# Expert weights split once, kept in DRAM and streamed through two slots; the up product in three split passes

**Profiler page.** How to read it: one execution, slowest core, us unless ns; L and a number is a source line. 1 busy time by engine, 2 the same in 40 slices (tenths; PEclk the granted TensorE clock), 3 DMA queues, 4 the chain that set the end, 5 groups by cost and what they waited for, 6 DMA issues and landing times. The chain is left out here.

```text
span 1890.2 us, 33640 instructions
## 1 busy us (share of the span) xinstructions
PE 1673.1 (89%) x9112; PEld 1259.1 (67%) x9113; DVE 1289.4 (68%) x2938; ACT 795.8 (42%) x1620; POOL 679.8 (36%) x788
## 2 busy tenths in 40 slices
PE   3789999999944999999993799999984799999997
PEld 3678878887733666666662688888873466666664
DVE  6368988888867666666664477777768566666664
ACT  2378888888731222222221444444431222222221
POOL 2223333233300555555552421211210355555554
PEclk9999999999955999999997899999995899999999
DMA  4000101010055232322325001100016123233232
GB/s 147 1 1 7 45 23 33 22 44 22 11 167 195 43 50 46 47 48 45 51 45 158 27 29 39 39 22 22 22 34 231 35 45 48 48 47 49 45 50 35
DMA packets 80312, 100.06 MB, mean 53 GB/s; under 512 B 18160, under 2 KB 71664, under 8 KB 79760
## 3 DMA queue, kind: packets, MB, share of 16 engines
q0 software_dynamic: 27408, 38.22, 12.7%
q1 hardware_dynamic: 49968, 56.11, 8.9%
q10 hardware_dynamic: 2896, 5.24, 0.8%
HBM read 63.50 MB, written 36.05 MB: 53 GB/s over the span
## 5 line engine op out<-in xcount | busy, mean ns | idle before, releaser
L642 PE MATMUL BK<-W,KEEP 128*128 x1136 | 545.8, 604 | 2.4 <-ACT KEEP L668 2.4
L642 PEld LDWEIGHTS BK<-W,KEEP 128*128 128x128 f32 x1136 | 195.9, 192 | 152.8 <-issue 146.9
L677 ACT ACTIVATE HIDDEN_HI<-BK 128x512 fp32r<-128x512 f32 x142 | 84.8, 597 | 469.1 <-PE BK L652 469.1
L234 PE MATMUL BK<-W_HI,HIDDEN_HI 128*128 x568 | 171.9, 303 | 3.3 <-DVE HIDDEN_LO L742 3.3
L609 POOL COPY IDC<-IDX 128x1 int32 (+1 forms) x142 | 104.0, 732 | 168.3 <-SPq L146 149.2
L236 PE MATMUL BK<-W_HI,HIDDEN_LO 128*128 x568 | 159.8, 281 | 0.0
L235 PE MATMUL BK<-W_LO,HIDDEN_HI 128*128 x568 | 159.4, 281 | 0.0
L611 POOL DMA_INDIRECT KEEP<-xn_dram,IDC x142 | 143.3, 1009 | 41.1 <-POOL IDC L609 41.1
L684 DVE COPY GATE<-KEEP 128x1 f32 x142 | 21.8, 154 | 191.7 <-PE BK L642 191.7
L975 DVE SCALAR_TENSOR_TENSOR PHASE<-PHASE 128x256 f32<-128x256 f32 x288 | 124.9, 500 | 38.0 <-ACT PHASE L1331 38.0
L693 DVE TENSOR_TENSOR KEEP<-BK,X 128x512 f32<-128x512 f32 x142 | 98.3, 692 | 70.1 <-PE BK L642 70.1
(11 more groups left out here) (296 smaller groups left out, 4396.3 us busy)
## 6 DMA issues: line engine op xcount, KB each, us to landing
W<-in_w SPq DMA_DIRECT2D x9, 1024.0 KB, 11.0
PHASE<-in_w SPq DMA_DIRECT2D x2, 4096.0 KB, 14.7
X<-in_b SPq DMA_DIRECT2D x2, 4096.0 KB, 24.1
X<-in_u SPq DMA_DIRECT2D x2, 2048.0 KB, 12.4
acc_dram<-X SPq DMA_DIRECT2D x16, 256.0 KB, 2.5
xn_dram<-W SPq DMA_DIRECT2D x16, 256.0 KB, 2.2
X<-acc_dram SPq DMA_DIRECT2D x16, 256.0 KB, 5.8
out<-X SPq DMA_DIRECT2D x16, 256.0 KB, 2.1
```

Source lines behind the costliest of these rows:

```text
L234: pe.matmul(out, hi, w_hi, start=start, stop=False)
L642: i = eng.matmul(BK[2 * p + n][:, :], XTF[:, p, k, :], W1v[:, ds(e, 1), k, n * HF:(n + 1) * HF], start=k == 0, stop=k == KD - 1)
L677: eng.activation(HTH[:, p], BK[5][:, :], ACT.Copy).then_inc(r["hth"], 1)
```

**Starting point.**

- median of 3 runs: 1886.95 us
- the profiled execution's own time: 1891.96 us
- span of the profile: 1890.2 us
- TensorE busy: 1673.1 us, 89%
- VectorE busy: 1289.4 us, 68%
- ScalarE busy: 795.8 us, 42%
- GpSimd busy: 679.8 us, 36%
- granted clock, whole span: 0.945
- 0 to 505 us (mixer): TensorE busy, clock: 435.36 us, 0.99
- 505 to 600 us (end of the mixer, router): 52.22 us, 0.59
- 600 to 1005 us (experts, first round): 398.82 us, 0.99
- 1005 to 1480 us (attention, router): 388.92 us, 0.89
- 1480 to 1890 us (experts, second round): 397.79 us, 0.99

**Task.**

```python
x = x + mixer(layernorm(x))
x = x + ffn(layernorm(x))
x = x + attention(layernorm(x))
x = x + ffn(layernorm(x))

def ffn(x):
    scores = x @ Wr.T + br                                # 8 experts
    w = softmax(scores)
    idx = top_k(scores + biases, 2)
    val = w[idx] / sum(w[idx])
    h = einsum('md,ndh->nmh', x, Wl1) + bl1               # up: 256 -> 1024
    a, b = h[..., :512], h[..., 512:]
    y = einsum('nmh,nhd->nmd', silu(a) * b, Wl2) + bl2    # down: 512 -> 256
    return einsum('mn,nmd->md', ew(idx, val), y)
```

**Patch.** The expert weights are no longer kept in SBUF as they come. During mixer chunks 3 to 14 they are loaded in 24 pieces of 128 x 1024, split into a high part (ScalarE, a copy to fp32r) and a low part (GpSimd, the difference), and stored to a DRAM tensor in blocks of 512 columns, up and down weights of an expert together (3 MB). In the expert rounds two slots of SBUF hold the split weights of two experts; when the last tile of an expert is through, the weights of the next but one are loaded into its slot. The up product is then three matmuls for each of the two halves of D, as the down product is, and the gathered rows are split too (ScalarE high, VectorE low). The transposes of tile t+2 go ahead of the second up pass, and TensorE's register reads and the waits for the next tile stand between matmuls of the up and down products. The splitting of the down weights in the router stage falls away. In the mixer the residual is read again from DRAM, since its tile holds the pieces to be split.

```diff
+        RING = rounded("RING", "W1", 0, 2 * EW).rearrange("p (s n) -> p s n", s=2)
-            for i in range(4):
-                act.activation(W2HI[:, w2_part(i)], W2[:, w2_part(i)], ACT.Copy).then_inc(R[f]["w2_hi"], 1)
...
-                dve.tensor_tensor(W2LO[:, w2_part(i)], W2[:, w2_part(i)], W2HI[:, w2_part(i)].bitcast(f32), ALU.subtract)
+        def ring_load(sp, n):
+            sp.dma_start(in_parts(RING[:, n % 2].bitcast(f32)), w_split[n % E].rearrange("j p n -> p j n")).then_inc(ring_loaded[n % 2], 16)
+        def ring_here(sp, n):
+            sp.wait_ge(ring_loaded[n % 2], 16 * (n // 2 + 1))
+            sp.sem_inc(weights_here, 1)
+        def ring_rest(sp, f):
+            for e in range(2, E):
+                sp.wait_ge(R[f]["y"], sp.value_load(ENDS[0:1, e - 2:e - 1], min_val=1, max_val=SLOTS_T))
+                ring_load(sp, f * E + e)
+                ring_here(sp, f * E + e)
...
+            def next_slot(p):
+                eng.reg_alu(raised, coming, E * f + 1, ALU.add)
+                eng.reg_alu(awaited, raised, 1, ALU.max)
+                eng.reg_alu(up_slot[p], coming, 1, ALU.bitwise_and)
...
-            def pe_up(t, p, n):
+            def pe_up(t, p, n, between={}):
+                s = slot(up_slot[p])
                 if n == 0:
-                    take_expert(p)
-                e = expert(p)
-                if n == 0:
-                    eng.wait_ge(r["xt"], t + 1)
-                need(eng, r["hb" if n else "ha"], t - 1)
+                    eng.wait_ge(weights_here, awaited)
+                else:
+                    need(eng, r["hb"], t - 1)
                 for k in range(KD):
-                    i = eng.matmul(BK[2 * p + n][:, :], XTF[:, p, k, :],
-                                   W1v[:, ds(e, 1), k, n * HF:(n + 1) * HF], start=k == 0, stop=k == KD - 1)
+                    ...
+                    eng.matmul(out, XFH[:, p, x], hi, start=k == 0, stop=False)
+                    if k == 0 and n in between:
+                        between[n]()
+                    eng.matmul(out, XFH[:, p, x], lo, start=False, stop=False)
+                    if k == 1 and n and 2 in between:
+                        between[2]()
+                    i = eng.matmul(out, XFL[:, p, x], hi, start=False, stop=k == KD - 1)
...
+            def dve_xt(t, p):
+                need(eng, r["up1"], t - 1)
+                eng.wait_ge(r["xth"], t + 1)
+                eng.tensor_tensor(XFL[:, p], BK[4][:, 0:D], XFH[:, p].bitcast(f32), ALU.subtract).then_inc(r["xt"], 1)
...
                     if eng_name == "pe":
...
                         if there(t + 1):
-                            pe_up(t + 1, o, 0)
+                            pe_up(t + 1, o, 0, parts)
                         pe_hidden(t, p)
-                        if there(t + 1):
-                            pe_up(t + 1, o, 1)
                         if there(t + 2):
                             pe_transpose(t + 2, h + 1, p)
-                        pe_down(t, p)
+                        if there(t + 1):
+                            pe_up(t + 1, o, 1, parts)
...
+                        pe_down(t, p, not there(t + 2))
...
+            for c in range(NC + 3):
+                n = c - 3
+                if 0 <= n < UNITS:
+                    store_split(n, 0)
+                if n >= 0:
+                    store_rows(n)
+                if 0 <= n < UNITS:
+                    next_raw(n, 0)
+                if 1 <= c <= NC:
+                    sp.wait_ge(M["sum"], c)
+                    if c < NC:
+                        load_sum(c)
+                    store_sum(c - 1)
+                if 0 <= n < UNITS:
+                    store_split(n, 1)
+                    next_raw(n, 1)
...
+                    act.activation(RAWHI[:, h], RAW[:, h], ACT.Copy).then_inc(M["w_hi"], 1)
...
+                    ins = pool.tensor_tensor(RAWLO[:, h, x], RAW[:, h, x], RAWHI[:, h, x].bitcast(f32), ALU.subtract)
```

More of the change, by code:

```diff
@@ L87, in hybrid_block @@
         IDC = sb("IDC", 4, i32)
+        ENDS = sb("ENDS", E, i32)
         PHASE = sb("PHASE", 18848)
@@ L149, in hybrid_block @@
         dve_step, act_step, pool_step, pe_step = sem("dve_step"), sem("act_step"), sem("pool_step"), sem("pe_step")
-        loaded_small, loaded_w1, loaded_b = sem("loaded_small"), sem("loaded_w1"), sem("loaded_b")
-        loaded_w2 = [sem(f"loaded_w2_{f}") for f in range(2)]
+        loaded_small, loaded_b = sem("loaded_small"), sem("loaded_b")
+        ring_loaded, weights_here = [sem(f"ring_loaded{s}") for s in range(2)], sem("weights_here")
+        raw_loaded, split_stored = ([sem(f"{n}{h}") for h in range(2)] for n in ("raw_loaded", "split_stored"))
         loaded_x = [sem(f"loaded_x{b}") for b in range(2)]
@@ L156, in hybrid_block @@
         acc_dram = nc.dram_tensor("acc_dram", [NTOK + P, D], f32, kind="Internal").ap()
+        EW = 2 * (KD * 2 * HF + KF * D)
+        w_split = nc.dram_tensor("w_split", [E, EW // HF, P, HF], f32, kind="Internal").ap()
+        in_parts = lambda ap: ap.rearrange("p (j n) -> p j n", n=HF)
         take = carve(PHASE)
@@ L201, in hybrid_block @@
         XNT1 = STATS[:, 32:32 + P]
+        XRES = X[:, 0:2 * D].rearrange("p (b d) -> p b d", b=2)
+        HALF = 1024
+        RAW = X[:, 2 * D:2 * D + 2 * HALF].rearrange("p (h n) -> p h n", h=2)
+        RAWLO, RAWHI = (rounded(n, "X", 2 * D + i * 2 * HALF, 2 * HALF).rearrange("p (h n) -> p h n", h=2)
+                        for i, n in enumerate(("SPLIT_LO", "SPLIT_HI")))
+        LOGITS0 = X[:, 2 * D + 4 * HALF:2 * D + 4 * HALF + NQ * E]
+        UNITS = E + E // 2
         LN4, LNP4, LNT4 = (STATS[:, 4 * i:4 * i + 4] for i in range(3))
@@ L207, in hybrid_block @@
         XT0 = XDT
[L210 to L217, removed]
+        RING = rounded("RING", "W1", 0, 2 * EW).rearrange("p (s n) -> p s n", s=2)
+        B2 = W1[:, 2 * EW:2 * EW + E * D].rearrange("p (e n) -> p e n", e=E)
+        assert 2 * EW + E * D <= (E - 1) * KD * 2 * HF
         B1 = X[:, 0:E * 2 * HF].rearrange("p (e n) -> p e n", e=E)
@@ L227, in hybrid_block @@
                     for i, n in enumerate(("HIDDEN_HI", "HIDDEN_LO")))
+        ftake(4 * HF)
+        XFH, XFL = (rounded(n, "KEEP", ftake.at[0] + 2 * i * D, 2 * D).rearrange("p (b n) -> p b n", b=2)
+                    for i, n in enumerate(("TOKENS_HI", "TOKENS_LO")))
+        ftake(4 * D)
         def split_matmul(pe, out, hi, lo, w_hi, w_lo, start, stop):
@@ L372, in hybrid_block @@
             "xtr", "xs", "xdt", "xdec", "dx", "square", "ln", "sum", "xn", "xn_tr", "xn_t", "logits", "logits_out",
[L373 removed]
+            "sum_stored", "rows_stored", "x_here", "w_hi", "w_lo")}
         ROUTE = {n: sem(f"route_{n}") for n in (
             "exp_in", "exp_out", "routed", "summed", "onehot", "listed", "idx", "weighed", "weights_stored", "gate",
[L377 removed]
+            "tr", "xt", "xth", "up0", "up1", "ha", "silu", "hb", "gated", "htr", "ht", "y", "yo", "hth")}
         R = [{**ROUTE, **{n: sem(f"{n}_{f}") for n in ("gath0", "gath1", "scat0", "scat1")}} for f in range(2)]
@@ L519, in route_dve @@
                 st.after()
+            st(dve.tensor_copy(ENDS[:, :], g["END"]))
             dve.tensor_copy(EXPERT[:, :], g["EF"]).then_inc(r["routed"], 1)
@@ L560, in route_sp @@
         def route_sp(sp, f):
-            sp.wait_ge((A if f else M)["sum_stored"], 16 * NC)
+            if f:
+                sp.wait_ge(A["sum_stored"], 16 * NC)
+            else:
+                sp.wait_ge(R[f]["exp_in"], 1)
             sp.dma_start(B1, b1.unsqueeze(0).broadcast_to([P, E, 2 * HF])).then_inc(loaded_b, 16)
@@ L594, in experts @@
                 under_way = [eng.alloc_register(f"{eng_name}_expert{p}_{f}") for p in range(2)]
+            if eng_name == "pe":
+                up_slot, down_slot = ([eng.alloc_register(f"{n}_slot{p}_{f}") for p in range(2)] for n in ("up", "down"))
+                raised, awaited = (eng.alloc_register(f"{n}_{f}") for n in ("raised", "awaited"))
             def fetch_expert(t):
@@ L600, in take_expert, with slot @@
                 eng.reg_mov(under_way[p], coming)
+            def next_slot(p):
+                eng.reg_alu(raised, coming, E * f + 1, ALU.add)
+                eng.reg_alu(awaited, raised, 1, ALU.max)
+                eng.reg_alu(up_slot[p], coming, 1, ALU.bitwise_and)
             def expert(p):
                 return eng.snap(under_way[p], min_val=0, max_val=E - 1)
+            def slot(register):
+                return eng.snap(register, min_val=0, max_val=1)
             def gather(t, p):
@@ L653, in pe_hidden, with pe_ready, pe_down @@
                 i.then_inc(r["htr"], 1)
-            def pe_down(t, p):
-                e = expert(p)
-                need(eng, r["yo"], t)
+            def pe_ready(t):
+                eng.wait_ge(r["xt"], t + 1)
+                need(eng, r["ha"], t - 1)
+            def pe_down(t, p, last):
+                s = slot(down_slot[p])
                 eng.wait_ge(r["ht"], t + 1)
```

(143 more changed lines are left out.)

25 lines of the change are left out of this document (3 added, 22 removed).

**Predicted.** The prediction took TensorE to bound the expert stages. From 1887 us it took 97 (product) and 18 (routing) and added 15 (mixer) and 15 (loads): 1802 us, 1755 to 1850 in 8 cases of 10; faster by over 0.2% at 0.91.

**After the run.** Run time stayed within half a per cent, up by 0.21%.

| | before | after |
|---|---|---|
| median, same chip, 14 runs each | 1887.95 us | 1892.76 us |
| lowest to highest | 1885.75 to 1891.97 | 1886.74 to 1896.52 |
| ratio, 95% interval | | 1.0021 (1.0012 to 1.003) |
| span of the profile | 1890.2 us | 1894.1 us |

What follows compares the result with a forecast made beforehand.

Steps and rivals of the forecast that it cites:

- Twelve split matmuls in place of four fp32 ones save 0.68 us a tile, 97 us: Expert tiles: 12 split products at 0.23 us take 2.76 us against 3.44; 0.68 us less a tile, 97 over 142.
- The forecast of 4.97 us a tile (5.65 - 0.68): Expert tiles: the period of 5.65 us, read from one pass to the next tile's same pass, falls by 0.68 us.
- the other engines would allow about 5.0 us a tile: Expert tiles: the other engines hold a period of about 5.0 us, VectorE staying under 4.5 us with one more subtraction.
- A load is 33 us and slows the scatters, 15 us: Expert rounds: 12 loads of 3 MB, 33 us each, slow the scatters and make experts with few tiles wait; 15 us added.
- The mixer gives back 15 us: 12 mixer chunks: ScalarE's copies, GpSimd's subtractions, and stores and reloads in SyncE's line add 15 us.
- The routers lose 18 us: Routing: VectorE's rounding of the down weights, 8.9 us before the barrier once a round, goes away; 18 us less.
- The strongest way to the other side: Expert rounds: loads land late, 55 us against 43 of tiles, TensorE stands 12 us for each; mixer 15 more; 1946 us.

**Why the prediction was wrong.**

The main cause: the faster product was real, but most of its gain was lost inside the two expert rounds, to gaps between TensorE's matmuls that go with register work and register addresses (58 us) and to gathers that come late beside the weight loads (38 us). With the loads, the register work and the register addresses taken away the kernel took 1796.1 us, 4.96 us a tile.

- *Twelve split matmuls in place of four fp32 ones save 0.68 us a tile, 97 us.* This step failed. It took 0.23 us from start to start, read in the mixer, times 12; most steps are 0.23 us here too, but not all 12 follow each other without a gap: the changed kernel has steps of 0.30 to 0.61 us among them. With the loads in the rounds left out, 70 tiles took 376.3 us against 391.5 before: 15 us a round, 30 in all. Leaving out the reads of the next expert's number and the slot arithmetic brought 34 us, making the weights' addresses constant (and the number that one wait compares with) another 24. Together that is 58 us over 142 tiles, 0.41 us a tile, 60% of what a tile was to save. Both were measured only in the kernel without the loads.
- *Why the same kind of work cost little before.* Before, the up product's address also came from a register, and the read of the expert stood in the same loop, but behind matmuls that take 0.86 us. Putting the fp32 up product back into the changed loop (no loads) gave 5.51 us a tile and nearly no gap in its pass 0. So with the register work in place the split form was worth 5.51 - 5.38 = 0.13 us a tile. That the register work gets no lead over matmuls of 0.23 us fits this; the traces show the gaps and what removes them, not the sequencer itself. The down product, whose matmuls were short before as well, began with a gap of about 0.1 us in both kernels.
- *The forecast of 4.97 us a tile (5.65 - 0.68)* is near the 4.96 us without loads, register work and register addresses, but in part by luck: the 5.65 was one tile, where the mean was 5.59, and the constant addresses also shortened the down product, which the forecast had left as it was. Nor is 1796.1 us to be held against 1802, which has 15 us for the loads in it; without them the forecast is 1787. That the other engines would allow about 5.0 us a tile is borne out.
- *A load is 33 us and slows the scatters, 15 us.* Also wrong, in size and in what TensorE waits for. A load landed in 12.4 us and the weights came in time. While it ran the DMA engines were full (358 GB/s in one window of 3 us). Scatters were slowed, as forecast (up to 8.0 us in place of 3.8), but TensorE waited for the gathered rows of a tile, which took 6.5 us in one place instead of 2.8; then it ran at a granted clock of 0.52, the 1.2 GHz level, for some 3 us. Twelve such places cost 38 us: without the loads the time was 1854.4 us against 1892.8. The Trainium skill, "DMA: Bandwidth & Descriptors", section "Queues, rings and completion order", says that each DMA engine goes round the queues that have work, a packet of descriptors at a time. The trace agrees as far as it goes: the gather came before the load's end (681.8 and 684.0 us), but at more than twice its time.
- *The mixer gives back 15 us.* Near in size, 13.7 us, but the 15 was put, not worked out. The reason given (ScalarE's copies, GpSimd's subtractions, SyncE's line) was too wide. Without GpSimd's subtractions alone a chunk of the mixer was back from 28.3 to 27.0 us, as before, and the time 14 us lower. VectorE had been busy 462.6 us to the end of the mixer against 425.6 before, with 1005 instructions against 1006; without the subtractions it was 425.9. The Trainium skill, "SBUF — State Buffer", section "SBUF: two separate sides", says that VectorE and GpSimd share a pair of ports, and that of a GpSimd instruction that reads SBUF and a VectorE one with two inputs from SBUF the first to start holds it to its end. The trace fits this, though it does not show the ports: VectorE's product of 128x256 with two operands from SBUF, 288 times, had a mean of 543 ns in the changed kernel, 500 before and 500 without the subtractions.
- *The routers lose 18 us.* Right: the two stages became 9.2 and 10.7 us shorter, and TensorE's pause ahead of a round's first tile fell from 13.8 to 5.4 us at its longest. No run put the rounding of the down weights back by itself.
- *The strongest way to the other side* had the loads landing late under gathers and scatters. It was the reverse: the gathers came late under the loads. Its outcome (weights too late) appeared only when the loads were cut into 12 pieces in sequence, at 1915.4 us.

The measured terms add up: 1888 - 30 - 20 + 14 + 40 = 1892 us: the product, the routers, the mixer and the loads, with the 40 taken from the tiles of the two rounds (18.4 and 21.5 us above those without loads). Against the forecast the product is 67 us short and the loads are 25 us dearer; the rest is within 2 us. Not tried: the register reads at another place, and loads in two or three pieces.

**What to carry to other kernels.**

A term "n matmuls at their step" holds only where nothing stands between them: before cutting a long matmul into short ones, count the register reads, the register addresses and the waits of that loop, which the long ones may be covering (here 58 us). When weights move from SBUF to a stream, ask what small transfers share the DMA engines with it: it was the rows of the next tile that came late, not the weights. Work on an engine with time to spare can slow a busy one: GpSimd's subtractions made VectorE's mixer work 37 us longer here.

**What the runs showed of the hardware that was not expected.**

- With the weights' addresses taken from a register, and one wait's number too, 142 tiles took 24 us longer than with constants. The time did not spread over the 24 matmuls of a tile: it stood in gaps of up to 0.1 us around the heads of two passes, and the steps inside the passes were the same 0.23 and 0.12 us either way.
- Behind a pause of 2.7 us TensorE ran at the lower clock: granted 1.00 in the 3.2 us that hold the pause, 0.52 in the 3.1 us behind it, with 0.43 us from matmul to matmul in place of 0.23.
- 3 MB in rows of 2 KB landed in 12.4 us, while 1 MB of the fp32 weights in the kernel before had a median of 11.0 us. Four of those nine were issued within 10 us of each other, behind a load of 4 MB, so the time from issue to landing was no rate to scale by size.
